# One transformer kernel, attention slots 2 to 7: first pairs of scores ahead of the transposes, K's copy on ScalarE

### What is the reference?

```python
def block(x, c):                       # x (8, 128, 144), c (8, 1, 144)
    ada = silu(c) @ W_ada + b_ada
    shift_msa, scale_msa, gate_msa, shift_mlp, scale_mlp, gate_mlp = jnp.split(ada, 6, axis=-1)
    h = layernorm(x) * (1.0 + scale_msa) + shift_msa
    q, k, v = split_heads(h @ W_qkv + b_qkv)
    attn = softmax(einsum('blhd,bmhd->bhlm', q * D ** (-0.5), k))
    o = einsum('bhlm,bmhd->blhd', attn, v)
    x = x + gate_msa * (o @ W_proj + b_proj)
    h = layernorm(x) * (1.0 + scale_mlp) + shift_mlp
    return x + gate_mlp * (gelu(h @ W_fc1 + b_fc1) @ W_fc2 + b_fc2)
```

### What does the change do?

On slots 2 to 7 of either layer each engine gets a list of its own, `pair_slot`. TensorE begins it with `pair_x`, then come the transposes of O, h, q and k, the transposes of o, the product for q, k, v, and `pair_y`. ScalarE begins with the first exponential, copies Q and K of sequence i+1, and copies V behind the second exponential (ahead of it in slot 5). K of sequences 3 to 7 is copied by ScalarE (before: 5 and 6). VectorE subtracts the low part of q and k last in its slot (in slot 5 ahead of the maximum). ScalarE's casts of the next layer's weights stand behind Q2's copy.

```diff
--- before.py
+++ after.py
@@ -237,7 +237,11 @@
         FIRST_NORMS = 3
 
         def k_on_scalar(b):
-            return GB < b < B - 1
+            return 2 < b
+
+        def pair_first(i):
+
+            return 2 <= i < B
 
         def transposes(i):
 
@@ -579,9 +583,7 @@
                 q0, n0 = 2 * B * l, B * l
                 if l == 0 and i == 1:
                     exp_half(n0, 0)
-                if 0 <= i + 1 < B and k_on_scalar(i + 1):
-                    evac_kt(n0 + i + 1)
-                for q in transposes(i)[0:1] if not late_transposes(i) else []:
+                for q in transposes(i)[0:1]:
                     if q < B:
                         evac_ht(q0 + q, n0 + q)
                     else:
@@ -591,14 +593,8 @@
                     gelu(NG * l, 0, 1)
                 if 0 <= i + 1 < B:
                     evac_q1(n0 + i + 1)
-                if i in (6, 7) and l + 1 < L:
-                    if i == 6:
-                        act.wait_ge(qkv_done, n0 + B)
-                    high_weights(i - 6, l + 1, raw_q, wq, 3 * C, raw_q_in, wq_hi)
                 if 0 <= i - 1 < B and (l > 0 or i > 1):
                     exp_half(n0 + i - 1, 0)
-                for q in late_transposes(i):
-                    evac_htm(q0 + q, n0 + q - B)
                 if 0 <= i + 2 < B:
                     split_qkv(n0 + i + 2)
                 if 0 <= i - 2 < B:
@@ -613,7 +609,7 @@
                 if i == B:
                     high_part(q0 + norms(i)[0])
                     nc.scalar.activation(table[:], mhalf[:], ACT.Gelu_apprx_tanh)
-                elif 1 <= i <= B - 4 or i >= B - 1:
+                elif i == 1 or i == LAST:
                     for q in split_norms(i)[0]:
                         high_part(q0 + q)
                 if 0 <= i < B:
@@ -624,6 +620,37 @@
                     evac_ot(n0 + i - 1)
                 if i == B:
                     high_part(q0 + norms(i)[1])
+
+            def pair_slot(l, i):
+                q0, n0 = 2 * B * l, B * l
+                exp_half(n0 + i - 1, 0)
+                for q in transposes(i)[0:1] if not late_transposes(i) else []:
+                    evac_ht(q0 + q, n0 + q)
+                if i + 1 < B:
+                    evac_q1(n0 + i + 1)
+                    evac_kt(n0 + i + 1)
+                evac_o(n0 + i - 2)
+                if i + 2 < B:
+                    act.wait_ge(qkv_done, n0 + i + 3)
+                    cast_qk(n0 + i + 2)
+                    if i == B - 3:
+                        copy_v(n0 + i + 2)
+                for q in late_transposes(i):
+                    evac_htm(q0 + q, n0 + q - B)
+                exp_half(n0 + i - 1, 1)
+                evac_q2(n0 + i)
+                if i <= B - 4 or i == B - 1:
+                    for q in split_norms(i)[0]:
+                        high_part(q0 + q)
+                if i >= B - 2 and l + 1 < L:
+                    if i == B - 2:
+                        act.wait_ge(qkv_done, n0 + B)
+                    high_weights(i - B + 2, l + 1, raw_q, wq, 3 * C, raw_q_in, wq_hi)
+                for q in transposes(i)[1:]:
+                    evac_htm(q0 + q, n0 + q - B)
+                if i < B - 3:
+                    copy_v(n0 + i + 2)
+                evac_ot(n0 + i - 1)
                 for q in split_norms(i)[1] if i == B - 4 else norms(i) if B - 4 < i < B - 1 else []:
                     high_part(q0 + q)
 
@@ -683,7 +710,10 @@
             copy_v(2)
             for l in range(L):
                 for i in range(1 if l == 0 else 0, LAST + 1):
-                    slot(l, i)
+                    if pair_first(i):
+                        pair_slot(l, i)
+                    else:
+                        slot(l, i)
                 q0, n0 = 2 * B * l + B, B * l
                 gelu(NG * l, 0, 3)
                 gelu(NG * l, 0, 4)
@@ -875,6 +905,28 @@
                 if 0 <= i - 2 < B:
                     gate(n - 2, i - 2)
                 for q in norms(i + 1) if i < LAST else [2 * B - 1]:
+                    stats(l, q)
+
+            def pair_slot(l, i):
+                q0, n = 2 * B * l, B * l + i
+                normalise(n - 2)
+                neg_max(i, n, 1)
+                split_max(n)
+                for q in split_norms(i)[0]:
+                    if q >= B:
+                        scale_mlp(q0 + q, l, q - B)
+                        shift_mlp(q0 + q, l, q - B)
+                if i == B - 3:
+                    low_qk(n + 2)
+                if i + 1 < B:
+                    neg_max(i + 1, n + 1, 0)
+                for q in split_norms(i)[1]:
+                    scale_mlp(q0 + q, l, q - B)
+                    shift_mlp(q0 + q, l, q - B)
+                gate(n - 2, i - 2)
+                if i < B - 3:
+                    low_qk(n + 2)
+                for q in norms(i + 1):
                     stats(l, q)
 
             def between(l):
@@ -1208,11 +1263,9 @@
                     transpose_h(q0 + 2)
                 if 0 <= i + 1 < B:
                     transpose_k(l, i + 1, n + 1)
-                elif i == B - 1:
-                    fc1(l, 0, 0, (0,))
                 if l > 0 and i == 0:
                     transpose_q(1, n + 1)
-                for q in transposes(i)[0:1] if (l == 0 or i > 0) and not late_transposes(i) else []:
+                for q in transposes(i)[0:1] if l == 0 or i > 0 else []:
                     if 1 <= q <= B:
                         pe.wait_ge(lo_done, n - i + q)
                         if l == 0 and i == 1:
@@ -1238,14 +1291,6 @@
                     fc1(l, 0, 1)
                 if i > 0 and 0 <= i + 2 < B:
                     qkv(l, i + 2, q0 + i + 2, n + 2)
-                for q in late_transposes(i):
-                    pe.wait_ge(ht_evac, q0 + q)
-                    transpose_h(q0 + q)
-                if i == B - 2:
-                    pe.wait_ge(kt_evac, n + 2)
-                    keep_warm(b6, 2)
-                elif i == B - 1:
-                    fc1(l, 0, 0, (1,))
                 if 0 <= i - 2 < B:
                     transpose_o(n - 2)
                 if 0 <= i <= B:
@@ -1268,6 +1313,38 @@
                 if 0 <= i - 1 < B:
                     for half in range(2):
                         values(i - 1, n - 1, half)
+
+            def pair_slot(l, i):
+                q0, n = 2 * B * l, B * l + i
+                pair_x(i, n)
+                transpose_ot(l, i - 2, n - 2)
+                if i == B - 1:
+                    fc1(l, 0, 0, (0,))
+                for q in transposes(i)[0:1] if not late_transposes(i) else []:
+                    pe.wait_ge(lo_done, n - i + q)
+                    transpose_h(q0 + q)
+                if i + 1 < B:
+                    transpose_q(i + 1, n + 1)
+                    if i == B - 2:
+                        keep_warm(b6, 2)
+                    transpose_k(l, i + 1, n + 1)
+                for q in late_transposes(i):
+                    pe.wait_ge(ht_evac, q0 + q)
+                    transpose_h(q0 + q)
+                transpose_o(n - 2)
+                if i + 2 < B:
+                    qkv(l, i + 2, q0 + i + 2, n + 2)
+                pair_y(i, n)
+                if i == B - 1:
+                    fc1(l, 0, 0, (1,))
+                transpose_q2(i, n)
+                project(l, i - 2, n - 2)
+                for q in transposes(i)[1:]:
+                    pe.wait_ge(lo_done, n - i + B)
+                    pe.wait_ge(ht_evac, q0 + q)
+                    transpose_h(q0 + q)
+                for half in range(2):
+                    values(i - 1, n - 1, half)
 
             def between(l):
 
```

### What does the profiler show before the change?

How to read it: one execution, slowest core, us unless ns; L and a number is a source line. 1 busy time by engine, 2 the same in 40 slices (tenths; PEclk the granted TensorE clock), 3 DMA queues, 4 the chain that set the end, 5 groups by cost and what they waited for, 6 DMA issues and landing times.

```text
span 168.5 us, 5045 instructions
## 1 busy us (share of the span) xinstructions
PE 154.9 (92%) x1825; PEld 128.0 (76%) x1825; DVE 115.6 (69%) x309; ACT 118.4 (70%) x236; POOL 93.8 (56%) x258
## 2 busy tenths in 40 slices
PE   7798989999999999999899889999999999999993
PEld 5466777887886778789668778778778788788893
DVE  6578778897798775369237977887978776335122
ACT  3348888898997687973768466989997676962420
POOL 8565558878827478687777355466644046560000
PEclk9999999999999999999999999999999999999999
DMA  5954842243330740033000003330330000001101
GB/s 118 283 187 97 322 106 77 67 109 75 107 105 4 174 138 2 4 105 127 0 0 4 2 0 83 105 107 23 90 107 4 0 4 0 4 0 37 35 21 53
DMA packets 10135, 12.15 MB, mean 72 GB/s; under 512 B 879, under 2 KB 9719, under 8 KB 10111
## 3 DMA queue, kind: packets, MB, share of 16 engines
q1 hardware_dynamic: 9790, 11.76, 24.0%
q10 hardware_dynamic: 320, 0.07, 0.2%
HBM read 11.01 MB, written 0.81 MB: 70 GB/s over the span
## 4 chain that ended last, share of the span: by engine, by line
PE 62%; POOL 11%; DVE 11%; issue 6%; ACT 6%; DMA 2%; POOLq 0%; DVEq 0%; ACTq 0%
PE S L1027 10%; DVE nm L797 8%; PE bank L1173 8%; PE bank L1097 8%; PE S L1154 5%; PE bank L991 4%; PE bank L1126 4%; PE bank L1081 4%; PE bank L970 4%; PE bank L981 3%; PE bank L1007 3%; PE bank L1112 2%; POOL rstd L396 2%; POOL HS L412 2%; PE bank L1183 2%
## 5 line engine op out<-in xcount | busy, mean ns | idle before, releaser
L797 DVE TENSOR_REDUCE nm<-S 128x8 f32<-128x1024 f32 x32 | 39.0, 1220 | 1.8 <-PE S L1018 1.3
L536 ACT ACTIVATE Pr<-S 128x1024 f32<-128x1024 f32 x32 | 32.8, 1026 | 6.5 <-PE S L1027 5.8
L412 POOL TENSOR_TENSOR HS<-hf,HS 128x128 fp32r<-128x128 f32 x28 | 13.3, 476 | 37.3 <-ACT HS L488 37.2
L1027 PE MATMUL S<-Q2T,KT 32*128 32x128 f32 x256 | 21.1, 282 | 3.1 <-DVE nm L797 3.1
L1027 PEld LDWEIGHTS S<-Q2T,KT 32*128 32x128 f32 x256 | 17.0, 185 | 9.3 <-ACT Pr L536 5.9
L1173 PE MATMUL bank<-w,GE 128*128 128x144 f32 (+1 forms) x160 | 23.2, 294 | 0.8 <-issue 0.5
L1173 PEld LDWEIGHTS bank<-w,GE 128*128 128x128 f32 (+1 forms) x160 | 20.6, 190 | 2.0 <-issue 0.7
L1018 PE MATMUL S<-KT,Q1T 27*128 27x128 f32 x256 | 19.8, 283 | 0.0
L396 POOL TENSOR_TENSOR rstd<-veps,mhalf 128x1 f32<-128x1 f32 x32 | 17.6, 550 | 2.7
L1097 PE MATMUL bank<-Pr,V 128*32 128x128 f32 x512 | 17.5, 276 | 0.2 <-ACT Pr L536 0.2
L1154 PE MATMUL S<-HTM,w 128*128 128x512 f32 x64 | 17.5, 409 | 0.0
(11 more groups left out here) (114 smaller groups left out, 335.8 us busy)
## 6 DMA issues: line engine op xcount, KB each, us to landing
MOD<-ada_scratch SPq DMA_DIRECT2D x12, 432.0 KB, 3.7
MOD<-ada_scratch SPq DMA_DIRECT2D x2, 864.0 KB, 6.0
wada<-in_w_ada SPq DMA_DIRECT2D x4, 216.0 KB, 5.1
raw<-in_w_fc SPq DMA_DIRECT2D x2, 288.0 KB
w<-in_w_fc SPq DMA_DIRECT2D x2, 288.0 KB
out_x<-X SPq DMA_DIRECT2D x8, 72.0 KB, 1.6
raw_q<-in_w_qkv SPq DMA_DIRECT2D x2, 216.0 KB
X<-in_x SPq DMA_DIRECT2D x1, 360.0 KB, 5.8
```

Of the source, the lines that this page charges most:

```text
L412: nc.gpsimd.tensor_tensor(hs[:, LO_A:LO_A + P], h[:, 0:P], hs[:, 0:P].bitcast(F32), ALU.subtract)
L536: nc.scalar.activation(Pr[:, half * HALF:(half + 1) * HALF], S2[:], ACT.Exp, scale=SCALE).then_inc(exp_done[half], 1)
L797: nc.vector.tensor_reduce(nm[:, n % 2, half * H // 2:(half + 1) * H // 2], s1_bank(b, half)[:].rearrange("p (h t) -> p h t", t=T), AX.X, A ...
L1027: last = nc.tensor.matmul(S2[:, k * BANK + g * T:k * BANK + (g + 1) * T], KT[r, n % 3, c], Q2T[r, c], start=True, stop=True)
```

### What were the times without the change?

| | before |
|---|---|
| time, median of 3 runs | 169.45 us |
| time of the profiled execution | 170.26 us |
| its span | 168.5 us |
| TensorE (PE) busy | 154.9 us, 92% |
| ScalarE (ACT) busy | 118.4 us, 70% |
| VectorE (DVE) busy | 115.6 us, 69% |
| GpSimd (POOL) busy | 93.8 us, 56% |
| chain that ended last, by engine | PE 62%, POOL 11%, DVE 11%, issue 6%, ACT 6%, DMA 2% |
| granted TensorE clock, mean | 0.999 |

### Faster or slower?

Change in run time: -1.1%.

| | before | after |
|---|---|---|
| time, median of 20 runs each | 169.70 us (169.22 to 170.15) | 167.88 us (167.18 to 170.06) |
| ratio after to before | | 0.9891, 95% interval 0.9879 to 0.9903 |
| span of the profiled execution | 168.5 us | 165.9 us |
| granted TensorE clock, mean | 0.999 | 1.000 |

The change makes the kernel 1.8 us faster; the ratio leaves out three slow runs of the changed kernel, of 169.70 to 170.06 us. These are lines of the page of the changed kernel: the busy times, and the chain that ended last with its shares of the span.

What follows compares the result with a forecast made beforehand. The prediction took TensorE as the bound, with one 0.25 us wait per slot. Gains of 1.5 us and 0.5 us, less 0.4 us for new waits, left 1.6 us: 169.45 - 1.6 = 167.85 us, given as 167.9, range 166.0 to 170.4 us.

Steps and rivals of the forecast that it cites:

- The main mechanism: Slots with scores: pair_x first lets the 1.2 us maximum end long before pair_y, removing TensorE's 0.25 us wait.
- The prediction's floor: TensorE's own work is about 5.8 us of a 6.06 us slot, so a slot can shrink to about 5.8 us.
- ScalarE's room: Three more K copies per layer, 0.59 us each, fit: ScalarE's 5.74 us of work stays just under TensorE.
- Slots 2 to 4: Both layers: the wait ahead of pair_y goes, 0.25 us per slot, 1.5 us in all.
- Slot 5: Both layers: ScalarE has another copy of h, some 0.5 us, so no gain is counted.
- Slot 6: Gain of 0.25 us in layer 1; nothing in layer 0, where GpSimd's chain sets the end of attention.
- Slot 7 of layer 1: Gain of 0.25 us from the wait that goes, half of the 0.5 us for slots 6 and 7.
- Slot 7 and the end of attention in layer 0: End of attention runs along GpSimd's chain with weight pieces (1.49 us at 63.58), so no gain.
- New waits: 0.4 us taken back: pair_y waits for both ScalarE copies behind the first exponential, and q and k are split late.
- The prediction's figure for the other side: ScalarE becomes the bound, pair_y held back 0.3 us in ten slots, about 171.5 us; chance of over 0.5% slower 0.22.

### Why was the prediction right in its sum, and which of its terms were not?

The attention of a layer runs in slots, one sequence further per slot, and each slot of TensorE has two pairs of scores, `pair_x` and `pair_y`. The change puts `pair_x` ahead of all transposes in slots 2 to 7 and lets ScalarE copy K there. Slot 5 is here the stretch from the `pair_y` of slot 4 to that of slot 5, and so on. The prediction was 167.9 us with a range of 166.0 to 170.4 us, from a gain of 1.6 us; 167.88 us was measured, 1.8 us under the 169.70 us of before (ratio 0.9891, 0.9879 to 0.9903). The main mechanism was as forecast. That the sum agrees so closely is in part luck, since several terms were wrong and cancelled.

**The main cause, as forecast.** Before the change TensorE stood 0.25 us ahead of `pair_y` in slots 2 to 5, until VectorE's maximum of 1.2 us over the result of `pair_x` was done. With `pair_x` first, five groups of transposes (the prediction counted four) and the product for q, k and v lie between the two, and the maximum ends 0.37 us before `pair_y` (at 110.71, `pair_y` at 111.08 us in layer 1). Slots of 6.05 us became slots of 5.81 us, with PE's busy time the same, 5.81 us in both. The prediction's floor of about 5.8 us was exact.

**ScalarE's room, as forecast, and what it is for.** The prediction asked whether ScalarE can carry three more copies of K per layer, counted 5.74 us of work from start to start, and said yes. In the changed kernel ScalarE still stands idle for about 0.36 us of such a slot. Runs showed that this half of the change is necessary and does nothing alone. With K's copies on ScalarE in the old order the kernel took 169.83 us, ratio 1.000. With the new order and those copies back on VectorE it took 169.85 us, ratio 1.001: `pair_y` then waits 0.3 us for K in slots 2 and 3 and 0.85 us in slot 6. With TensorE's order alone, all other lists as before, it took 190.31 us. Two counts of ScalarE's load are possible here, by lengths or from start to start, and they differ, since its instructions overlap by about a tenth of a microsecond: in the changed kernel the copy of h starts at 109.54, lasts 0.47 us, and the next copy starts at 109.89. The Trainium skill (ScalarE: Activation LUTs, What ACT_TABLE_LOAD costs) says that back-to-back ACTIVATEs overlap by about 93 ns; this trace, with 0.12 us, agrees roughly.

**Slots 2 to 4: 1.5 us forecast, 1.2 us measured.** Layer 1 gave 0.25, 0.25 and 0.24 us. Layer 0 gave 0.22, 0.23 and 0.02 us. In the last of these the `pair_y` that opens the stretch (34.81 us) took 0.83 us to the next transposes where its neighbours take 0.60 us: its first load of K as weights took 0.42 us, where 0.18 us is usual. It is no accident of one execution. The same load took 0.42 us with fc1's weight pieces left out and 0.38 us with K's copies back on VectorE, but 0.18 us with the split of q and k early in all slots. Its cause stays open.

**Slot 5: nothing forecast, 0.5 us measured. This step failed.** The prediction read 6.22 us as a slot in which a second h is transposed, and held that ScalarE, with one more copy of h there, would not let it shrink. But in the trace before the change only one h is transposed in that stretch, and the second one stands behind `pair_y` (48.06 us):

```profile
45.01 0.43 PE L970 MATMUL bank<-ident_r,HS 128*128 128x128 f32 x3
...
49.49 0.46 PE L970 MATMUL bank<-ident_r,HS 128*128 128x128 f32 x3
```

ScalarE's copy of the second h starts at 50.14 us, also outside the stretch. What made the slot 0.17 us longer than the others is a wait for the first h: its transposes start 0.53 us behind K's (44.48 us), in the slot before 0.37 us, and GpSimd's last step for this h ended at 44.86. With `pair_x` first that wait went in layer 1 together with the one for the maximum, and 6.23 us became 5.91 us. In layer 0 6.22 us became 6.02 us, since there the transposes behind `pair_x` now wait 0.30 us for a result of VectorE.

**Slot 6: 0.25 us forecast in layer 1 and nothing in layer 0, 0.42 and 0.43 us measured, and not by the wait that was counted.** Slots 6 and 7 have no product for q, k and v, so the maximum is not covered there. The wait for it ahead of `pair_y` was 0.32 us before and is 0.28 us after, in both layers. What shortened the slot is that the transposes of O, q and k left the stretch from `pair_y` to `pair_x` (4.12 us before, 2.87 us after, in layer 1) and went into the time that the maximum needs, from `pair_x` to `pair_y` (2.12 and 2.95 us). That is the idea of the change, but not the term of the sum.

**Slot 7 of layer 1: 0.25 us forecast, nothing measured in the end.** The 0.25 us was not there to be gained: before the change no wait stands before this `pair_y` (136.88 us), whose scores need no maximum.

```profile
136.88 0.66 PE L1027 MATMUL S<-Q2T,KT 32*128 32x128 f32 x8
```

The slot became 0.52 us shorter, and 0.55 us went back in the next stretch. The second part of fc1's first product, which stood ahead of `pair_y` in slot 7, now stands behind it, so this gain was only moved.

**Slot 7 and the end of attention in layer 0: nothing forecast, 0.57 us lost.** The prediction named GpSimd's chain and the qkv weight pieces of slot 7 as the bound, so that slots 6 and 7 give nothing. Slot 6 gave its 0.43 us, but the two stretches behind it lost 0.12 and 0.44 us. The chain is GpSimd's, but it binds earlier, with the weight pieces of fc1 in slot 5 (five in a row, 2.1 us), and it acts through VectorE: they delay the reciprocal of the standard deviation, that delays the shift of the normalised h, and the maximum stands behind the shift in VectorE's list, so that `pair_x` of slot 7 waits 0.86 us. With fc1's pieces of slots 2, 3 and 5 left out the changed kernel took 166.91 us, 1.0 us less, while the kernel before took 169.85 us, no less than with them. In the traces 0.70 us of it come from slot 7 and 0.21 us from slot 5, and 0.19 us are lost again behind slot 7. The old order had 0.69 us of slack in slot 7; the new one has none. Without the pieces the change would give 2.9 us. Behind slot 7 layer 0 still takes 4.14 us where layer 1 takes 3.78 us; no run tested whether the qkv pieces are the cause.

**New waits: 0.4 us taken back in the forecast.** `pair_y` does wait for both of ScalarE's copies now, but they end together with the product for q, k and v (K's copy at 110.99, `pair_y` at 111.08 us), and no row shows a wait for them. The late split of q and k is not a cost: with the split put early in all slots the kernel took 168.05 us, not less than 167.88 us. New losses did come, in other places: the 0.24 us of the slow weight load and the 0.30 us wait in slot 5, both in layer 0.

Against the forecast of 1.6 us the slots of both layers gave 2.0 us in the traces: +0.5 us in slot 5, +0.6 us in slot 6 and +0.4 us of waits that did not come as counted, against -0.3 us in slots 2 to 4, -0.25 us in slot 7 of layer 1 and -0.6 us at the end of layer 0. The medians say 1.8 us. The prediction's figure for the other side does not add up either: 0.3 us in each of ten slots is 3.0 us, and 169.45 + 3.0 is about 172.5 us, not 171.5 us.

### What carries over to other kernels?

If an engine waits a little in every round for a short chain of its own making (scores, maximum, scores), give the producer the first place in the round and let independent work cover the chain; but then see which operands now come last in the round, and which engine copies them, since the same copy in the wrong list gave all of the gain back. Count the gain only in rounds that have the wait and the work to cover it: here the last two slots of a layer had no product, and one of them no wait. Reordering one engine's list without the others' is not half of such a change: here it cost about ten times what the whole brought. And when a round gets shorter, work that was not on the path and comes at fixed places (weight pieces on GpSimd) can start to bind: compare two layers of the same code, one with and one without it, to find it.

### What did the runs show of the hardware that was not expected?

With TensorE's order changed alone, no wait of TensorE in the stretch quoted here was longer than 1.3 us, and in the slot that had it (30.25 to 37.58 us) PE was busy 6.01 of 7.33 us, at a granted clock of 1.00. Yet the granted clock was 0.80 in the slot behind it (37.58 to 46.30 us), a mix of the levels of 2.4 and 1.2 GHz, and PE was busy 7.54 us there for the same work. From 39 to 41 us the clock was 0.50, the lower level. The multiplication of probabilities by V lies in part there. It takes 1.08 us for its 32 matmuls in the changed kernel, and here:

```profile
40.09 1.87 PE L1101 MATMUL bank<-Pr,V 128*32 128x128 f32 x32
```

The mean clock of that execution was 0.946, against 1.000 for the changed kernel, and the slot at the mixed clock was 1.4 us longer than the one before it. Four executions of this kernel had mean clocks of 0.980, 0.946, 0.937 and 0.927 and took 187.06, 190.04, 190.57 and 191.96 us. The Trainium skill (TensorE: Matmul & The Clock Gate, Part 1) says that the throttled clock is the default state and that activity releases it. The trace agrees in that the clock fell in the kernel in which TensorE stood still most (PE busy 87% of the span, against 92 and 93% in the kernels before and after). Within the trace it is not so simple: from 50 to 60 us PE was busy only 7.78 of 10 us, and the clock stayed at 1.00. So the waits of this kernel cost more than their length; what made the clock fall where it did is not shown.
